# Gate projections ahead of values 1 to 3, and the sign matrices made in the MLP instead of in the front

## The diff under test

The gates' products go directly behind the turned chunk, `project_vz(0)` goes ahead of `turn_x(2)`, and values 1 to 3 stay behind gate 3. `signs()` is split; signs, scaled signs, their two turns and copies move into the MLP loop, into banks 1 and 0. The values of chunk 2 are copied out of PSUM by ScalarE instead of VectorE. Waits follow the banks. The core of the diff:

```diff
@@ PSUM
-        sign1_ps, bin2_ps = bank(2), bank(3)
+        sign1_ps, bin2_ps = bank(1), bank(0)
@@ TensorE: waits
 def project_qk(c):   # c == 0
-                    pe.wait_ge(S["sign1T_ok"], 1)
+                    pe.wait_ge(S["gs_ok"], NC - 1)
 def turn_k(c):       # c == 0
-                    pe.wait_ge(S["bin2T_ok"], 1)
+                    pe.wait_ge(S["gs_ok"], NC)
 def scores(c):       # c == 0
-                    pe.wait_ge(S["v_ok"], NC - 1)
-                    pe.wait_ge(S["v_act"], 1)
+                    pe.wait_ge(S["v_ok"], NC - 2)
+                    pe.wait_ge(S["v_act"], 2)
 def turn_sign1():
-                pe.wait_ge(S["gs_ok"], NC - 1)
+                pe.wait_ge(S["x2_ok"], NC)
 def turn_bin2():
-                pe.wait_ge(S["gs_ok"], NC)
+                pe.wait_ge(S["nT_ok"], NC)
 def turn_y(c):       # c == 0
-                    pe.wait_ge(S["x2_ok"], NC)
+                    pe.wait_ge(S["sign1T_ok"], 1)
 def hidden(n):       # n == 0
-                    pe.wait_ge(S["nT_ok"], NC)
+                    pe.wait_ge(S["bin2T_ok"], 1)
@@ TensorE: order
             keep_busy(2)
+            project_g(0)
             turn_x(1)
-            project_g(0)
+            project_vz(0)
             turn_x(2)
-            project_vz(0)
             project_g(1)
             turn_x(3)
             project_g(2)
             project_g(3)
             project_vz(1)
             project_vz(2)
-            turn_bin2()
             project_vz(3)
-            turn_sign1()
             decay(0)
...
             for n in range(4, NC * NI):
                 down(n - 2)
+                if n == 2 * NI - 1:
+                    turn_sign1()
                 if n == 2 * NI:
                     turn_n(NC - 1)
                 if n == 2 * NI + 1:
                     turn_y(0)
+                if n == 3 * NI:
+                    turn_bin2()
                 if n == 3 * NI + 1:
                     turn_y(1)
                 gate_up(n)
@@ ScalarE
             copy_xT(0)
+            silu_g(0)
             copy_xT(1)
-            silu_g(0)
-            signs()
             copy_xT(2)
+            copy_xT(3)
             silu_g(1)
-            copy_xT(3)
             silu_g(2)
             silu_g(3)
             nc.scalar.preload_act_table_set("natural_log_exp_and_others")
             soft_z(0)
             soft_z(1)
-            copy_bin2T()
-            copy_sign1T()
+            copy_v(NC - 2)
             decays(0)
+            copy_v(NC - 1)
             soft_z(2)
-            copy_v(NC - 1)
             decays(1)
...
                 silu(n)
+                if n == NI:
+                    make_sign1()
                 if n == 2 * NI - 2:
                     copy_nT(NC - 1)
+                if n == 2 * NI - 1:
+                    copy_sign1T()
+                    make_sign2()
+                if n == 3 * NI:
+                    copy_bin2T()
@@ VectorE
-            magnitude2()
-            scale_sign2()
             z_start(1)
             copy_v(1)
+            z_end(0)
             z_start(2)
-            copy_v(2)
-            z_end(0)
+            z_end(1)
             z_start(3)
-            z_end(1)
             scale_qk(0)
...
                 gated_up(n)
                 if n >= 3 and n % NI == 1:
                     moments1(n // NI - 1)
+                if n == NI:
+                    magnitude2()
+                if n == 2 * NI:
+                    scale_sign2()
```

More of the change, by code:

```diff
@@ L800, in silu, with make_sign1, make_sign2 @@
                     .then_inc(S["gates_ok"], 1)
-            def signs():
+            def make_sign1():
                 act.wait_ge(w12_in, 32)
                 act.activation(sign1[:, :, :], w1_in[:, :, :], ACT.Sign).then_inc(S["sign1_ok"], 1)
+            def make_sign2():
                 act.activation(sign2[:, :], w2_in[:, :], ACT.Sign).then_inc(S["sign2_ok"], 1)
```

## The program it belongs to

```python
h = rms(x, attn_norm_w)
q, k, v = h @ Wq, h @ Wk, h @ Wv                     # 64, 64, 128 columns, 4 heads
glog = log_sigmoid(h @ Wgk1 @ Wgk2 + bgk2) / 16      # decay of each key column
o = gated_linear_attention(q, k, v, glog)            # causal
o = rms(o, gnorm_w) * silu(h @ Wg)                   # the gates
x2 = o @ Wo + x
n = rms(x2, mlp_norm_w)
y = layernorm(x + x2 + (silu(n @ W_gate) * (n @ W_up)) @ W_down)   # the MLP, 352 wide

bw1 = mean(abs(w1), axis=1) * sign(w1)               # the binary FFN, 512 wide
bw2 = mean(abs(w2), axis=1) * sign(w2)
out = layernorm(y + gelu(y @ bw1.T + b1) @ bw2.T + b2)
```

## The kernel as it stood

| | before |
|---|---|
| time of the profiled execution / its span | 117.64 us / 115.8 us |
| TensorE matmul (PE) busy | 106.9 us, 92% |
| VectorE (DVE) busy | 77.5 us, 67% |
| ScalarE (ACT) busy | 62.0 us, 54% |
| GpSimd (POOL) busy | 40.1 us, 35% |
| PE on the chain that ended last | 77% of the span |

### Profiler output for the unedited kernel

How to read it: one execution, slowest core, us unless ns; L and a number is a source line. 1 busy time by engine, 2 the same in 40 slices (tenths; PEclk the granted TensorE clock), 3 DMA queues, 4 the chain that set the end, 5 groups by cost and what they waited for, 6 DMA issues and landing times.

```text
span 115.8 us, 2343 instructions
## 1 busy us (share of the span) xinstructions
PE 106.9 (92%) x811; PEld 79.6 (69%) x811; DVE 77.5 (67%) x272; ACT 62.0 (54%) x124; POOL 40.1 (35%) x74
## 2 busy tenths in 40 slices
PE   6977999999998989899999999999999999999940
PEld 6764769676675858584666664666669999999830
DVE  3998659899385667845395264398198475756892
ACT  4655579585264585956962205222357656555350
POOL 6465000005004080531109961505315653030451
PEclk9999999999999999999999999999999999999995
DMA  2974700001110000000000000000000000303014
GB/s 71 263 189 138 197 5 0 0 6 34 40 45 23 0 8 0 0 0 6 0 0 3 0 0 3 6 0 0 0 0 0 0 6 0 91 0 91 0 47 134
DMA packets 7514, 4.07 MB, mean 35 GB/s; under 512 B 1840, under 2 KB 7056, under 8 KB 7504
## 3 DMA queue, kind: packets, MB, share of 16 engines
q1 hardware_dynamic: 6752, 3.73, 11.9%
q10 hardware_dynamic: 752, 0.21, 0.8%
HBM read 2.49 MB, written 1.05 MB: 31 GB/s over the span
## 4 chain that ended last, share of the span: by engine, by line
PE 77%; DVE 10%; issue 5%; DMA 3%; SPq 1%; ACT 1%; POOLq 1%; POOL 0%; DVEq 0%
PE banks L590 9%; PE banks L550 9%; PE banks L524 8%; PE banks L531 8%; PE banks L381 5%; PE banks L463 4%; PE banks L438 4%; PE banks L397 3%; PE banks L487 3%; PE banks L576 3%; PE banks L578 3%; DMA xs<-_attn_hidden_states_dram 3%; PE banks L407 3%; PE banks L466 3%; PE banks L477 3%
## 5 line engine op out<-in xcount | busy, mean ns | idle before, releaser
L291 POOL TENSOR_SCALAR_AFFINE_SELECT att<-att 128x256 f32<-128x256 f32 x16 | 5.9, 407 | 31.0 <-ACT att L756 31.0
L827 ACT ACTIVATE hid<-banks,b_col,alpha 128x512 f32<-128x512 f32 x16 | 12.2, 776 | 7.6 <-PE banks L578 7.6
L550 PEld LDWEIGHTS banks<-w_down,act_T 128*128 128x128 f32 (+1 forms) x96 | 12.4, 191 | 5.6 <-issue 3.9
L1115 DVE TENSOR_TENSOR act_T<-banks,gate_s 128x512 f32<-128x512 f32 (+1 forms) x12 | 8.2, 687 | 11.8 <-PE banks L531 7.9
L799 ACT ACTIVATE gate_s<-banks 128x512 f32<-128x512 f32 (+1 forms) x12 | 6.9, 593 | 14.2 <-PE banks L524 14.2
L590 PEld LDWEIGHTS banks<-bin2T,hid 128*128 128x128 f32 x96 | 12.4, 191 | 0.9
L550 PE MATMUL banks<-w_down,act_T 128*128 128x128 f32 (+1 forms) x96 | 12.6, 276 | 0.2 <-DVE act_T L1115 0.2
L590 PE MATMUL banks<-bin2T,hid 128*128 128x128 f32 x96 | 12.6, 275 | 0.0
L524 PE MATMUL banks<-nT,w_gu 128*128 128x512 f32 (+1 forms) x24 | 12.3, 593 | 0.0
L531 PE MATMUL banks<-nT,w_gu 128*128 128x512 f32 (+1 forms) x24 | 12.3, 592 | 0.0
L344 POOL TENSOR_TENSOR ln_rs<-ln_ve,minus_half 128x1 f32<-128x1 f32 (+1 forms) x7 | 5.3, 754 | 12.6 <-DVE ln_ve L1159 12.6
(11 more groups left out here) (133 smaller groups left out, 229.2 us busy)
## 6 DMA issues: line engine op xcount, KB each, us to landing
xs<-_attn_hidden_states_dram SPq DMA_DIRECT2D x8, 128.0 KB, 3.4
out_dram<-xh SPq DMA_DIRECT2D x3, 256.0 KB, 2.3
w_in<-in_L_ffn_w_dram SPq DMA_DIRECT2D x2, 256.0 KB, 3.4
k_up<-qk SPq DMA_DIRECT2D x12, 32.0 KB, 2.0
out_dram<-xh SPq DMA_DIRECT2D x3, 64.0 KB, 1.6
gu_in<-in_L_attn_W_gate_dram SPq DMA_DIRECT2D x1, 176.0 KB, 3.1
gu_in<-in_L_attn_W_up_dram SPq DMA_DIRECT2D x1, 176.0 KB, 3.0
w_down<-in_L_attn_W_down_dram SPq DMA_DIRECT2D x2, 64.0 KB, 2.4
```

The costliest lines, as they stand in the source:

```text
L550: ins = pe.matmul(down_ps[c % 2][:, cols(t)], act_T[0:IW[j], n % 3, cols(t)], w_down[0:IW[j], j, :], start=(j == 0 and t == 0), stop=(j == ...
L827: act.activation(hid[:, n % 4, :], hid_ps[n % 3], ACT.Gelu, bias=b1_col[:, j:j + 1], scale=alpha1[:, j:j + 1]).then_inc(S["hid_ok"], 1)
L1115: dve.tensor_tensor(act_T[0:IW[j], n % 3, :], up_ps[n % 2][0:IW[j], :], gate_s[0:IW[j], n % 2, :], ALU.mult).then_inc(S["act_ok"], 1)
```

## On the chip

Change in run time: -0.39%.

The changed kernel took 117.34 us (median of 20 runs, 117.10 to 119.22) against 117.69 us before (median of 20, 117.57 to 118.42). The ratio is 0.9961, with a 95% interval of 0.9945 to 0.9976: 0.46 us faster, 0.28 to 0.65 us. It compares averages, 117.38 with 117.84 us, without the one slow run of 119.22 us, and so it is not the ratio of the medians. The prediction was 117.1 us, 0.5 us faster.

What follows compares the result with a forecast made beforehand. TensorE was taken to bound the kernel where the change acts: about 1.4 us net gained in the front, 0.5 us left after paying the turns back, so 117.6 - 0.5 = 117.1 us, range 116.3 to 118.0 us.

Steps and rivals of the forecast that it cites:

- The two turns of the sign matrices cancel: Front and MLP: two turns, 0.47 + 0.44 = 0.91 us, leave the front's chain and come back on the MLP's.
- Idle time filled before the third turn of x: Front, TensorE: gate 0 and values 0 fill idle 0.72 and 0.50 us; one more value product fits, about 1.3 us.
- Waits added in the front: Front: gate 3 waits for the silu of gate 1, 0.5 us; values 3 for the copy of values 1, 0.4 us.
- The sum: Whole kernel: net about 1.4 us gained in the front, 0.5 us after paying the turns back in the MLP.
- the oversized first term: Front, TensorE: the filled idle time, claimed as about 1.3 us by a count of the products.
- The copies between two silus of the MLP: MLP steps 5 and 6: sign work delays step 6's silu about 1.2 us, to 72.7, just before VectorE's 72.72.
- The named way to a slower kernel: Front waits eat all filled idle time, copies delay step 6's down product: 118.9 us; slower by over 1%, chance 0.09.

## Review

### Why the prediction's time was right, and which of its steps missed

The main cause: TensorE is the engine that sets the pace of the front, and the new order of the gates lets it work where it had waited for VectorE to scale x (0.72 us ahead of the second turn of x and 0.50 us ahead of the third). With the old order of gates put back and all else kept, the kernel took 117.93 us, a ratio of 0.9997 (0.9975 to 1.0019) to before; with the new order the ratio is 0.9961 (0.9945 to 0.9976). With the rest of the change in place, the order of the gates is worth about 0.36%, 0.4 us, near the whole measured gain of 0.46 us. The two intervals just touch, but the traces agree on the direction: from the first turn of x to the scores of chunk 0 TensorE takes 17.35 us with the old order of gates and 16.70 us with the new one, 0.65 us less. What the gates' order does without the other parts of the change was not run.

The first of the steps below rests on two rows of the timeline before the change, the end of the logits of chunk 0 on VectorE and the load of the weights of the decay product that takes them (PEld is TensorE's weight load):

```profile
20.56 0.42 DVE L960 SCALAR_TENSOR_TENSOR glog<-zb,z_na 128x256 f32<-128x256 f32 x1
...
21.03 0.97 PEld L397 LDWEIGHTS banks<-dsum,glog 128*128 128x128 f32 x8 [0.23 <-DVE glog L960]
```

- **The two turns of the sign matrices cancel: right in size, with a condition missed.** The forecast took 0.91 us off the front and put it back in the MLP. The MLP did pay 0.44 + 0.48 = 0.92 us on the chain. But the forecast called the 0.91 us free to take off, and here it missed a condition: the decay product of chunk 0 needs its logits, and before the change these were finished at 20.98 us, 0.06 us before the product started at 21.04. The load of its weights had already waited 0.23 us for them (the two rows above). With the sign work moved and nothing else, TensorE only waited instead (0.37 us for the copy of values 1, 0.43 us for the logits) and the kernel took 118.84 us, 0.84% slower than before. That the 0.91 us came off at all is owed to another part of the change, which finishes the logits of chunk 0 before those of chunk 2 are begun and leaves values 2 to ScalarE. The forecast did not name this part. With the old order of gates in both, it makes the way from the values of chunk 0 to the scores 0.70 us shorter in the traces (12.85 instead of 13.55 us); by the ratios of those runs it is worth 1.0084 - 0.9997, about 1.0 us.
- **Idle time filled before the third turn of x: mis-sized.** The forecast was 1.3 us: one value product of 1.30 us more ahead of the third turn, which would start no later. The idle time that it named is only 0.72 + 0.50 = 1.22 us, so the product did not fit whole. And 0.33 us stayed idle, as gate 0 cannot start until ScalarE has copied the first turned chunk, which the count left out. The third turn started at 11.91 instead of 10.98 us; 0.56 us of that is the later first turn of the profiled run, and 0.37 us is real. So 1.30 - 0.37 = 0.93 us were filled.
- **Waits added in the front: right.** Estimated at 0.5 us for gate 3 and 0.4 us for values 3, they measured 0.41 and 0.37 us. With the silu of gate 1 put ahead of the copy of turned chunk 3 the first wait vanished and the kernel took 116.85 us (ratio 0.9914), so this wait was on the path.
- **A term that the forecast lacked:** the decay product of chunk 0 takes 0.89 us on the chain instead of 1.15, as it no longer waits for its logits: 0.26 us.
- **The sum.** The forecast's own terms, 1.3 + 0.91 - 0.5 - 0.4, give 1.31 us in the front and 0.4 us in the end, 117.2 us; its 1.4 and 0.5 us are 0.1 too high. Measured, 0.93 filled + 0.91 turns - 0.41 - 0.37 + 0.26 = 1.32 us in the front, where the trace shows 1.34. That the forecast came so near is in part luck: the oversized first term was made up by the missing one. Less 0.92 us in the MLP, 0.4 us remain.
- **The copies between two silus of the MLP: right.** The forecast had the silu of step 6 end near 72.7 us, just in time. It ended at 72.14 in a profile whose MLP stands 0.34 us earlier there, 0.24 us before VectorE took it up at 72.38. The named way to a slower kernel (118.9 us; 117.6 and a delay of 1.2 us make 118.8) did not come about: the new waits in the front ate 0.78 us of the 0.93 us filled, and the copies delayed no product.

The Trainium skill says in "Perfetto Trace Analysis", section "Optimization Strategies", that where the matmul engine idles for other engines, those that block the critical path are the ones to optimize. This case agrees: one ScalarE instruction moved took 0.41 us of TensorE's waiting away.

What stays open: how much better the sign work stands in the front. With it put back there the kernel took 116.98 us (ratio 0.9918, 0.9889 to 0.9946), about 0.4% below the changed kernel, and its turn fills the 0.37 us wait of values 3. The intervals of the two ratios just touch; the traces give 0.30 us (0.62 us more in the front, 0.92 less in the MLP). So half of the change, the move of the sign work, most likely costs time that the new order earns. This and the earlier silu were not tried together.

### What to carry to other kernels

Work taken off a saturated engine is worth something only if the next input is ready earlier; read when the operand of the following instruction was finished. Here it was ready 0.06 us before that instruction started, and such a margin hides a wait nearly as long as the work that is taken out (0.91 us taken out, 0.37 + 0.43 us waited). A piece without close dependences, as a turn of weights, is worth most just ahead of an instruction that waits. And a reorder that fills one gap can make new waits through shared PSUM banks, here 0.41 and 0.37 us: count which older reader each product now stands behind.

### What the runs showed of the hardware that was not expected

The same eight warm-up products ahead of the first turn of x took 1.05 us in the profiled run before and 1.92 us in the one after. The rows are of the two timelines, before first:

```profile
4.31 1.05 PE L608 MATMUL banks<-busy 128*128 128x128 f32 x8
```

```profile
4.41 1.92 PE L607 MATMUL banks<-busy 128*128 128x128 f32 x8
```

In both runs the first twelve such products, from 1.10 us on, took 2.93 us, 0.24 us each, and the record gives a granted clock of 1.00 for this stretch. So in one run TensorE had about doubled its pace by 4.3 us, in the other it had not by 6.3 us. In the profiled run with only the sign work moved it still had not at 9.55 us: four such products from there on took 1.02 us, where the four behind the first turn of x took 0.61 us in the two runs above. The Trainium skill, in "TensorE: Matmul & The Clock Gate", section "What's actually happening", has the engine's clock at 1.2 GHz by default and at 2.4 GHz once activity has released it, at a point that varies from run to run. The durations agree, though the column of the granted clock does not show it.

For the changed kernel this matters more than before. In its profile the chain of waits leads back through the first turn of x, at 7.86 us, to these products, while before the change the third turn waited for VectorE, and the chain led through VectorE's scaling. With the silu of gate 1 moved earlier, the profiled execution started its first turn at 7.85 us and was the longest of its six, 117.32 us against 116.62 to 116.88. Whether late starts make all the longer runs is not shown, as one execution of each kernel has a trace.
